# Second products of an expert layer, in part in three rounded passes, with a ring of six chunks

### Which function is being tuned?

```python
# x: (4, 512, 128); a core has 256 rows of it
x = x + attention(layernorm(x), ctx)
x = x + experts0(layernorm(x))
x = x + conv_memory(ctx, layernorm(x))
xf = layernorm(x)                                  # what follows is _L1_ffn_ref
scores = softmax(xf @ w_router.T)                  # E = 8 experts
expert_weights, expert_indices = top_k(scores, 2)
h = silu(xf @ w1[e]) * (xf @ w3[e])                # 176 units each: 8 * 176 = 1408 = 11 * 128
y = h @ w2[e]
x = x + sum(expert_weights * y[expert_indices])
```

### What was edited?

The first eight second products are put into three passes like the first ones. For this the first 8 * 128 columns of w2 are split into a high and a low part, by ScalarE and by a third adding DMA of GpSimd; the chunk's `hidden` is rounded by ScalarE (two chunks behind the silu) and its low part is subtracted by GpSimd. The gates' product stands behind the fourth pair, six pairs run ahead, and VectorE weighs chunk 0 before it takes chunk 1. ScalarE's order of negations is changed.

```diff
-    AHEAD = 5
-    LAG = 5
-    WEIGH_LAG = 1
+    AHEAD = 6
+    LAG = 6
+    SPLIT = 8
+    ROUND_LAG = 2
...
+            pool.wait_ge(w2_negated, 2)
+            pool.dma_start(w2_p[lo][:, :], w2_pack[:, 0:P * SPLIT], accum_op=ALU.add).then_inc(w2_lo, 16)
             deviation(2)
             deviation(3)
+            for c in range(SPLIT):
+                pool.wait_ge(hidden_hi, c + 1)
+                pool.tensor_tensor(hidden_p[lo][:, c, :], hidden[:, c, :], hidden_p[hi][:, c, :].bitcast(f32), ALU.subtract
+                                   ).then_inc(hidden_lo, 1)
...
+            act.wait_ge(ld_w3, 16)
+            negate(w3_p[lo], w13_in[:, 1, :], PIECES[1], w3_negated)
             x_high(0)
-            act.wait_ge(ld_w3, 16)
-            for at in PIECES:
-                negate(w3_p[lo], w13_in[:, 1, :], at, w3_negated)
+            negate(w3_p[lo], w13_in[:, 1, :], PIECES[0], w3_negated)
+            act.wait_ge(ld_w2, 16)
+            negate(w2_p[lo], w2_in, slice(P * SPLIT // 2, P * SPLIT), w2_negated)
             exponentials(0)
+            negate(w2_p[lo], w2_in, slice(0, P * SPLIT // 2), w2_negated)
...
                 high_part(w3_p, w13_in[:, 1, :], at, w3_hi)
+            high_part(w2_p, w2_in, slice(0, P * SPLIT), w2_hi)
...
+                if 0 <= c - ROUND_LAG < SPLIT:
+                    act.wait_ge(hidden_ready, c - ROUND_LAG + 1)
+                    act.activation(hidden_p[hi][:, c - ROUND_LAG, :], hidden[:, c - ROUND_LAG, :], ACT.Copy).then_inc(hidden_hi, 1)
...
-            for c in range(NCH):
+            gate_in(0)
+            weigh(0)
+            gate_in(1)
+            for c in range(2, NCH):
                 gate_in(c)
-                if c >= WEIGH_LAG:
-                    weigh(c - WEIGH_LAG)
-            for c in range(NCH - WEIGH_LAG, NCH):
-                weigh(c)
+                weigh(c - 1)
+            weigh(NCH - 1)
...
             def second(c):
+                if c < SPLIT:
+                    pe.wait_ge(hidden_lo, c + 1)
+                    three_passes(ps_y[:, 0:S], [w[:, P * c:P * c + P] for w in w2_p], [h[:, c, :] for h in hidden_p],
+                                 start=False, stop=False)
+                    return
...
-            first(AHEAD - 2)
-            first(AHEAD - 1)
+            first(3)
             pe.wait_ge(gateT_ready[1], 1)
             pe.matmul(ps_gate, flat(expert_rows[:, :, :]), gate1T[:, :], start=True, stop=True).then_inc(gb_psum, 1)
+            for c in range(4, AHEAD):
+                first(c)
             pe.wait_ge(ld_w2, 16)
+            pe.wait_ge(w2_hi, 1)
+            pe.wait_ge(w2_lo, 16)
             for c in range(AHEAD, NCH):
                 first(c)
                 if c >= LAG:
```

More of the change, by code:

```diff
@@ L120, in block_program @@
         w3_p = [sb(f"w3_{s}", [P, EH], f32r) for s in ("hi", "lo")]
+        w2_p = [sb(f"w2_{s}", [P, P * SPLIT], f32r) for s in ("hi", "lo")]
         KT_p = [sb(f"KT_{s}", [P, NKEY], f32r) for s in ("hi", "lo")]
@@ L173, in block_program @@
         hidden = sb("hidden", [P, NCH, S])
+        hidden_p = [sb(f"hidden_{s}", [P, SPLIT, S], f32r) for s in ("hi", "lo")]
         yT = sb("yT", [P, S])
@@ L203, in block_program @@
         idle_ready, heads_ready = sem("idle_ready"), sem("heads_ready")
-        w1_negated, w3_negated = sem("w1_negated"), sem("w3_negated")
+        w1_negated, w3_negated, w2_negated = sem("w1_negated"), sem("w3_negated"), sem("w2_negated")
+        w2_hi, w2_lo, hidden_hi, hidden_lo = (sem(s) for s in ("w2_hi_s", "w2_lo_s", "hidden_hi_s", "hidden_lo_s"))
         negmaxT_zeroed, gateT_zeroed, convZ_zeroed = sem("negmaxT_zeroed"), sem("gateT_zeroed"), sem("convZ_zeroed")
@@ L900, in _ @@
             pe.wait_ge(xT_hi[1], TILES)
-            for c in range(AHEAD - 2):
+            for c in range(3):
                 first(c)
```

### Where does the old version spend its time?

The page is one execution under the profiler, slowest core; times in us unless marked ns, Lnnn a source line. Parts: engine busy times, 40 slices in busy tenths (PEclk is TensorE's granted clock), DMA queues, the critical chain, the costliest instruction groups (busy, mean ns, idle before and its releaser), DMA issues.

```text
span 44.2 us, 814 instructions; the slowest of 8 cores (43.6 to 44.2 us)
## 1 busy us (share of the span) xinstructions
PE 39.7 (90%) x260; PEld 35.8 (81%) x260; DVE 30.8 (70%) x133; ACT 22.4 (51%) x57; POOL 10.4 (23%) x24
## 2 busy tenths in 40 slices
PE   0999998999999999999999998999999999999600
PEld 0999895979987979879997886999999999998200
DVE  2877675997062979999985997894559997666000
ACT  3952256047945449449984905297943333330300
POOL 4863518000190049530053342000000000000000
PEclk9999999999999999999999999999999999999999
DMA  0396899999996100769998981000000000000011
GB/s 0 82 246 65 225 338 286 285 326 301 306 300 242 59 16 0 61 81 194 211 188 168 214 173 20 0 0 0 0 7 0 15 0 0 0 0 0 0 61 57
DMA packets 1654, 5.01 MB, mean 113 GB/s; under 512 B 209, under 2 KB 754, under 8 KB 1650
## 3 DMA queue, kind: packets, MB, share of 16 engines
q1 hardware_dynamic: 1360, 3.52, 28.1%
q0 software_dynamic: 288, 1.44, 18.5%
q10 hardware_dynamic: 2, 0.00, 0.0%
HBM read 4.83 MB, written 0.13 MB: 112 GB/s over the span
## 4 chain that ended last, share of the span: by engine, by line
PE 80%; DVE 5%; issue 3%; ACT 2%; POOLq 1%; POOL 1%
PE bank L896 11%; PE bank L689 10%; PE bank L679 10%; PE bank L683 9%; PE bank L680 9%; PE bank L817 4%; PE bank L754 4%; PE bank L709 2%; PE bank L727 2%; PE bank L700 2%; PE bank L781 2%; DVE xc L438 1%; DVE bn L430 1%; POOLq L70 1%; POOL rstd L289 1%
## 5 line engine op out<-in xcount | busy, mean ns | idle before, releaser
L689 PE MATMUL bank<-idle_operand 128*128 128x256 f32 x31 | 7.2, 380 | 1.2 <-DVE idle_operand L515 1.2
L679 PE MATMUL bank<-x1T_hi,w_hi 128*128 128x256 f32 x22 | 7.4, 336 | 0.0
L689 PEld LDWEIGHTS bank<-idle_operand 128*128 128x128 f32 x31 | 6.0, 270 | 1.2 <-DVE idle_operand L515 1.2
L683 PE MATMUL bank<-x1T_lo,w_hi 128*128 128x256 f32 x22 | 6.3, 286 | 0.0
L403 ACT ACTIVATE silu_h<-bank 128x256 f32<-128x256 f32 x11 | 4.0, 377 | 4.6 <-PE bank L683 4.6
L680 PE MATMUL bank<-x1T_hi,w_lo 128*128 128x256 f32 x22 | 6.2, 281 | 0.0
L289 POOL TENSOR_TENSOR rstd<-var_eps,minus_half 128x1 f32<-128x1 f32 (+1 forms) x7 | 4.0, 572 | 9.2 <-DVE var_eps L442 9.2
L659 DVE TENSOR_TENSOR gated<-bank,silu_h 128x256 f32<-128x256 f32 x11 | 4.6, 420 | 2.0 <-ACT silu_h L403 2.0
L896 PE MATMUL bank<-hidden,w_in 128*128 128x256 f32 x22 | 5.8, 384 | 0.0
L665 DVE TENSOR_TENSOR hidden<-bank,gated 128x256 f32<-128x256 f32 x11 | 4.5, 416 | 0.5 <-PE bank L913 0.5
L679 PEld LDWEIGHTS bank<-x1T_hi,w_hi 128*128 128x128 f32 x22 | 4.1, 188 | 0.2
(11 more groups left out here) (166 smaller groups left out, 88.9 us busy)
## 6 DMA issues: line engine op xcount, KB each, us to landing
w_in<-w_pack SPq DMA_DIRECT2D x3, 704.0 KB, 9.8
w_lo<-w_pack POOLq DMA_DIRECT2D x2, 704.0 KB, 8.3
ffn_in<-ffn_pack SPq DMA_DIRECT2D x1, 520.0 KB, 5.4
conv_w<-conv_pack SPq DMA_DIRECT2D x1, 256.0 KB, 10.6
keys_in<-key_pack SPq DMA_DIRECT2D x1, 145.0 KB, 2.3
x<-x_rows SPq DMA_DIRECT2D x1, 128.0 KB, 2.4
attn_in<-attn_pack SPq DMA_DIRECT2D x1, 128.0 KB, 3.3
out<-yT SPq DMA_DIRECT2D x1, 128.0 KB, 1.8
```

The source lines that it names most:

```text
L679: pe.matmul(o, lhs[hi], rhs[hi], start=start, stop=False)
L683: return pe.matmul(o, lhs[hi], rhs[lo], start=False, stop=stop)
L689: pe.matmul(free_bank[:, 0:S], idle_operand[:, 0:P], idle_operand[:, :], start=True, stop=True)
```

### How fast was the old version?

| what | value |
|---|---|
| time, median of 2 runs | 46.55 us (45.88 and 47.22) |
| the profiled execution's own time | 46.03 us |
| its span, slowest core (core 2) | 44.2 us |
| spans of the 8 cores | 43.6 to 44.2 us |
| TensorE busy | 39.7 us (90%) |
| VectorE, ScalarE, GpSimd busy | 30.8, 22.4, 10.4 us |
| share of the chain that ended last: TensorE, VectorE | 80%, 5% |

### What happened to the run time?

Faster: a run takes 1.0% less time than it did.

The changed kernel took 45.58 us (median of 32 runs) against 46.04 us (median of 31): the ratio is 0.990, 95% interval 0.9881 to 0.992, so about 0.46 us faster, which is within 2%. The forecast was 45.4 in a range of 44.9 to 46.2. Medians are over all executions; the ratios and their intervals leave out the slower ones that every kernel has in some share (of the changed kernel 11 of the 32, ten of 46.59 to 47.19 us and one of 63.38).

The account below looks back on a forecast made before the run. The prediction took TensorE's gapless passes in the last layer as the bound: 46.03 - 0.6 = about 45.4 us, range 44.9 to 46.2. It named 0.1 taken off for GpSimd and about 0.1 that may return.

Parts of the forecast that it names:

- TensorE sets the end of the layer: Last layer: TensorE's passes follow without a gap, the last twelve running to the end of the layer.
- Eight products save 0.075 us each: TensorE's second products: eight at 0.43 us become three passes of 0.12, 0.36 us; 0.6 us less on the path.
- GpSimd needs 0.65 to 0.7 us for a chunk: GpSimd's subtractions of 256 elements in the layer: eight fit if started near 32.7, the last with little room.
- set ScalarE aside: ScalarE in the layer: a chunk costs 0.35 us more, still below TensorE's 1.07 for a chunk.
- The price of the late low part: End of the layer, TensorE's last rounded second products: 0.1 us taken off for GpSimd's little room.
- The 0.1 us that the first second product lost may return: TensorE's first second product: with second products one pair later, about 0.1 us that it lost may return.
- The work added ahead of the layer fits into ScalarE's waits: ScalarE before the layer: about 1.2 and 1.0 us added, mostly taken in by waits of 1.00 and 1.50 us.
- The way to a slower kernel: GpSimd in the layer: 1.3 us a chunk, TensorE waits, about 49 us; slower by over 2% given 0.10.
- only moves: The gates' product on TensorE in the last layer: it changes place only; no size given.

Follow-up runs that it names:

- the kernel with the fill: The changed kernel without GpSimd's eight subtractions, the low parts of hidden set to zero once by GpSimd ahead of the layer; 49.4 us median, ratio 1.0488.

### Why was the prediction right, and which terms were off?

The main cause of the 0.46 us is TensorE's price for the eight second products (w2 with `hidden`). A plain f32 product of 256 columns takes about 0.44 us of TensorE's row of passes (1.15 us from one to the next, less 0.71 for the pair of first products between), three rounded passes take 0.36. With everything else of the change kept and only these products put back to plain f32, the kernel took 45.94 us and the last layer, from TensorE's first pass of it to the start of ScalarE's last copy, 13.62 us; with the passes, 45.58 and 13.18.

- TensorE sets the end of the layer, its passes standing end to end: held, but for one late product near the end. Before and after it is busy nearly throughout, and the layer shortened from 13.70 to 13.18 us on all eight cores alike.
- Eight products save 0.075 us each, 0.6 together: right, a little low (1.15 less 0.71 is 0.44, not the 0.43 that it was priced at). Where nothing held the passes back (GpSimd's subtractions left out, zeros in place of the low parts), the layer was 12.95 us against 13.62 with plain products, 0.67 us or 0.084 each. The Trainium skill ("FP8 and Floating Point Precision", TensorE Precision Notes) puts true FP32 at four passes through the array; the trace agrees roughly, 0.44 us against 0.119 for one rounded pass being 3.7.
- GpSimd needs 0.65 to 0.7 us for a chunk, so that its eight subtractions, started near 32.7, end at 38.3 and leave little room at the end, worth 0.1 us: the place was right, the size too small, and the engine that sets the pace was another. On core 7 of the changed kernel the eighth low part was there at 39.18, and the eighth rounded product of TensorE started late. A subtraction took 0.74 us, 0.04 more than the upper guess, so that 528 elements at 1.31 us do not scale down in proportion; but the pace is that of ScalarE's roundings, which start 0.757 us apart on average (33.40 to 37.94, six steps; before every second one ScalarE waits for VectorE's product, 0.16 us the last time). Each subtraction starts 0.49 to 0.53 us after its rounding, the last (0.50) like the first (0.49), before which GpSimd was idle; over all eight cores it is 0.49 to 0.54. The prediction had set ScalarE aside as faster than TensorE's 1.07 us a chunk, which is TensorE's pace only while pairs stand between the second products; at the end a product takes 0.36.
- The price of the late low part: 0.23 us and not 0.1, by the layer without the subtractions (12.95 us against 13.18). TensorE waits 0.09 us, and 0.11 more goes because the weight load, which otherwise starts 0.11 us ahead of its pass, starts together with it. The kernel waits for the low part ahead of all three passes, though only the third reads it. By the rows that third pass was due at 39.38, 0.20 us after the low part was there, so a wait ahead of it alone should cost nothing; this was not run.
- The 0.1 us that the first second product lost may return: it did, and the gates' product took about half of it back. Before, that product started 0.04 us late and took 0.10 us more than those behind it; with the new order alone, all products plain, neither is seen. But in its new place the gates' product starts at 31.48 and the next pass at 31.68, 0.20 us later, where before the step behind it was 0.12. The new order alone shortened the layer by 0.08 us.
- The work added ahead of the layer fits into ScalarE's waits: held. They shrank from 1.00 and 1.50 us to 0.38 and 0.55, and nothing behind them moved; with the added work and without it (plain products both times) the kernels took 45.94 and 45.92 us.
- The way to a slower kernel, GpSimd at 1.3 us a chunk beside a busy VectorE: it did not happen. GpSimd's 0.737 to 0.744 us a chunk is even, and VectorE's products take 0.41 to 0.42 us beside it, where they took 0.41 to 0.43 before. The Trainium skill ("SBUF — State Buffer", Who interferes with whom) says that a VectorE instruction with at most one input in SBUF, outside its two-port modes, does not contend with GpSimd; these have one input in PSUM, and the trace agrees.

The sum of the forecast was 0.6 off 46.03, though it says that 0.1 of the gain is taken off for GpSimd: it comes out only if the 0.1 that may return is counted against that. The layer gave 0.08 for the order and 0.67 for the passes, and lost 0.23 to the late low part: 0.52, and the times say 0.46. The passes' gain was 0.07 us larger than forecast and the loss at the end 0.13 larger, so the forecast came as close as it did in part by luck.

One step was taken for granted rather than priced: that the gates' product "only moves". The order that it belongs to decides whether the passes gain at all. With the passes kept and the old order put back (five pairs ahead, gates behind the fifth, chunk 0 weighed after VectorE takes chunk 1) the kernel took 46.77 us, 1.6% slower than before the change, because TensorE waited 1.12 us for the first low part and its first rounded product started 1.28 us later than the step of 0.12 would have it. How the parts of the order share this was not run. An estimate from the rows: the earlier gates let VectorE weigh chunk 0 at 31.95 instead of 32.56 (layers that start at 28.00 and 27.98), 0.61 us, and the sixth pair ahead is 0.71 us of other work, so neither alone would have been enough.

### What carries over to other kernels?

When a product goes from plain f32 to three rounded passes, price it from the distance between starts and then follow the new operand: rounding and subtraction on two other engines add over a microsecond between the value and its product (here 32.41 to 33.64 for the first chunk), which must be bought with distance, by an earlier input and a longer ring. Engines that were idle can take the splitting for next to nothing, but the last piece comes when TensorE has no pairs left to run ahead of it, so look at the last one first, and let TensorE wait for a part only ahead of the pass that reads it. A wait on a full TensorE costs more than its length: behind a start that was late by 0.09 us the next step was 0.11 us too long, and behind one that was late by 1.28 us (34.29 to 34.52 in the kernel with the old order) as much.

### What did the runs show of the hardware that was not expected?

A fill by GpSimd, which reads nothing, stopped VectorE for all of its length: the multiplication of 128x128 f32 from SBUF to SBUF went from 0.28 to 1.80 us beside a fill of 1.81 us. The Trainium skill ("SBUF — State Buffer", Who interferes with whom) has it that `tensor_scalar` may use the port pair that VectorE shares with GpSimd, and that whoever comes second waits for the whole instruction; the trace agrees.

The same kernel shows what such a pause can set off. Busy time in stretches, core 5 and then core 6 of the kernel with the fill; the columns are the stretch, its length, busy time of TensorE, weight loads, VectorE, ScalarE and GpSimd with their instructions, granted clock, DMA share and GB/s.

```profile
27.00:28.80 1.80, 0.19 (x1) 0.00 (x0) 1.78 (x3) 0.55 (x2) 1.74 (x1) 1.00 0.95 189
28.80:30.60 1.80, 1.70 (x13) 1.59 (x14) 0.97 (x10) 0.43 (x2) 0.00 (x0) 1.00 0.04 7
30.60:33.60 3.00, 3.00 (x17) 2.86 (x16) 1.54 (x11) 1.73 (x3) 0.00 (x0) 0.50 0.00 0
...
27.00:28.80 1.80, 0.20 (x3) 0.21 (x3) 1.54 (x3) 0.31 (x2) 1.46 (x1) 1.00 0.81 159
28.80:30.60 1.80, 1.78 (x15) 1.66 (x15) 1.23 (x11) 0.70 (x3) 0.00 (x0) 1.00 0.00 0
30.60:33.60 3.00, 3.00 (x27) 2.95 (x27) 1.62 (x10) 2.36 (x5) 0.00 (x0) 1.00 0.01 3
```

On core 5 TensorE, all but idle from 27.0 to 28.8, was granted half the clock (1.2 GHz) from 30.6 to 33.6, when it was fully busy again, and got 17 passes through there. On core 6, after nearly the same pause, the clock stayed at 1.00 and 27 passes went through. In that execution six of the eight cores fell so (mean granted clock 0.963, on the other two 0.996 and 0.999). On those six the layer took about 14.5 us, on the other two 13.0: the pause of 1.7 us cost about 1.5 us more behind it. The kernel without subtractions and without the fill has no such pause, and its granted clock was 1.00 on all cores in the layer. What set the two cores apart the traces do not show.
